# Every reciprocal square root as one GpSimd pow in an attention kernel

## What was changed

The pow of each vector of variances or sums with the exponent -0.5, held in a small tile, is computed by GpSimd. Ln and Exp on ScalarE and the refinement on VectorE are gone, with their semaphores. In a step GpSimd does its low part, then the pow of 4 values per partition for the layernorm, then that of 8 values for the keys, then zt; VectorE keeps one product with the mask and one with the mean. The order of the pieces on GpSimd before the steps is rearranged around the pows.

```diff
@@ -317,7 +311,25 @@
                     nc.gpsimd.tensor_tensor(zTl[:, k, t].rearrange(flat), zT[:, k, t].rearrange(flat),
                                             zTh[:, k, t].rearrange(flat).bitcast(F32), ALU.subtract).then_inc(s_lo, 1)

+            def power(dst, src, ready, n, done):
+
+                pool.wait_ge(ready, n)
+                nc.gpsimd.tensor_tensor(dst, src, mhalf[:, 0:src.shape[1]], ALU.pow).then_inc(done, 1)
+
+            def norm_power(b, i):
+
+                power(ny[:, 8:12], nb[:, 8:12], s_nb, GPB * b + i + 5, s_ny)
+
+            def key_power(b, i):
+
+                g = GPB * b + i
+                if not (isinstance(b, int) and g + 2 < 2):
+                    pool.wait_ge(s_P, g + 1)
+                power(nr[:, i % 2, :], nb[:, 0:8], s_nb, g + 5, s_nr)
+
             pool.dma_start(mask8[:], mask.rearrange("b (p t) -> p b t", p=P)).then_inc(s_mask, 16)
+            nc.gpsimd.memset(mhalf[:], -0.5).then_inc(s_mhalf, 1)
+            pool.wait_ge(s_mhalf, 1)
             pool.wait_ge(s_w1, 16)
             for a in range(2):
                 nc.gpsimd.tensor_copy(vo[:, a, :, P], ident[:, P - 1:P].to_broadcast([P, H])).then_inc(s_vo, 1)
...
@@ -327,6 +339,10 @@
                     low_part(b, i)
                 if has(b, i, 4):
                     g4 = GPB * b + i + 4
+                    norm_power(b, i)
+                if has_keys(b, i):
+                    key_power(b, i)
+                if has(b, i, 4):
                     pool.wait_ge(s_mask, 16)
                     pool.wait_ge(s_lns, g4 + 1)
                     if not (isinstance(b, int) and b < 0):
...
@@ -337,13 +353,21 @@
                                                 nm[:, i % 2, t:t + 1], ALU.mult, ALU.add).then_inc(s_z, 1)
                     nc.gpsimd.tensor_copy(zt[:, i, :, P - 1], mk[:, i % 2, :]).then_inc(s_z, 1)

+            power(qnr[:, 0:B], qnb[:, 0:B], s_lnin, 1, s_lnout)
             step(-1, 0)
+            power(qnr[:, 0:8], qnb[:, 0:8], s_qnb, 1, s_qnr)
+            step(-1, 1)
             low_part(-1, 2)
-            step(-1, 1)
+            power(nr[:, 0, :], nb0[:], s_nb0, 1, s_nr)
             low_part(-1, 3)
-            for i in range(2, GPB):
-                step(-1, i)
+            step(-1, 2)
+            power(qnr[:, 8:16], qnb[:, 8:16], s_qnb, 2, s_qnr)
+            step(-1, 3)
             run_steps(pool, step)
+
+            def part_power(k, n):
+                lo, hi = PARTS[n]
+                power(qnr[:, lo:hi], qnb[:, lo:hi], s_t[f"var{k}"], n + 1, s_t[f"rsq{k}"])

             pool.wait_ge(s_x, 16)
             pool.wait_ge(s_bc, 32)
...
@@ -351,10 +375,12 @@
                                     .to_broadcast([P, B, P]), ALU.add).then_inc(s_xres, 1)

             for n, (lo, hi) in enumerate(PARTS):
-                pool.wait_ge(s_t["res"], n + 1)
+                part_power(1, n)
                 nc.gpsimd.tensor_tensor(xmid[:, lo:hi, :], xres[:, lo:hi, :],
                                         bc_["b_o"].rearrange("p (o d) -> p o d", o=1).to_broadcast([P, hi - lo, P]),
                                         ALU.add).then_inc(s_t["bo"], 1)
+            part_power(2, 0)
+            part_power(2, 1)

             terms = wex[:, 0]
             q = E // 4
...
@@ -381,13 +407,6 @@
             act.dma_start(bc[:], bcast.partition_broadcast(P)).then_inc(s_bc, 16)
             act.dma_start(row[:], rows).then_inc(s_bc, 16)

-            def rsqrt_guess(src, mid, dst, ready, done, n):
-
-                act.wait_ge(ready, n)
-                nc.scalar.activation(mid, src, ACT.Ln).then_inc(done, 1)
-                act.wait_ge(done, 2 * n - 1)
-                nc.scalar.activation(dst, mid, ACT.Exp, scale=-0.5).then_inc(done, 1)
-
             def copy(dst, src, ready, n, done):
                 act.wait_ge(ready, n)
                 nc.scalar.copy(dst, src).then_inc(done, 1)
...
@@ -419,15 +438,6 @@
                         last.then_inc(s_P_last, 1)
                 last.then_inc(s_P, 1)

-            def group_rsqrt(b, i):
-
-                n = GPB * b + i + 5
-                lo, hi = (0 if has_keys(b, i) else 8), (12 if has(b, i, 4) else 8)
-                act.wait_ge(s_nb, n)
-                nc.scalar.activation(nl[:, lo:hi], nb[:, lo:hi], ACT.Ln).then_inc(s_ny, 1)
-                act.wait_ge(s_ny, 2 * n - 1)
-                nc.scalar.activation(ny[:, lo:hi], nl[:, lo:hi], ACT.Exp, scale=-0.5).then_inc(s_ny, 1)
-
             def transposed_copy(b, i):

                 act.wait_ge(s_T, GPB * b + i + 4)
...
@@ -447,22 +457,16 @@

                 if has(b, i, 2):
                     square(b, i)
-                rsqrt_due = has(b, i, 2) or has(b, i, 4)
                 if has(b, i, 1):
-
-                    probabilities(b, i, {5: lambda: group_rsqrt(b, i)} if rsqrt_due else {})
-                elif rsqrt_due:
-                    group_rsqrt(b, i)
+                    probabilities(b, i)
                 if has(b, i, 3):
                     high_part(b, i)
                 if has(b, i, 0) and i == GPB - 1:
                     batch_sums(b)


-            rsqrt_guess(qnb[:, 0:B], qnl[:, 0:B], qny[:, 0:B], s_lnin, s_lnout, 1)
             copy(wproj[:], SA[:, 0:3, :], s_pe0, 1, s_wcopy)
             copy(zlT[:], PY, s_lT, 1, s_lTc)
-            group_rsqrt(-1, 0)

             def square_qk(n):
                 act.wait_ge(s_qk, n + 1)
...
@@ -846,12 +834,6 @@
                 v.tensor_scalar(mean, tmp[:, 4], 0.5, None, ALU.mult)
                 return v.scalar_tensor_tensor(var, tmp[:, 2], factor / P, tmp[:, 3], ALU.mult, ALU.add)

-            def newton(val, guess, tmp, dst, ln):
-
-                ln(v.tensor_tensor(tmp[:, 0], guess, guess, ALU.mult))
-                ln(v.scalar_tensor_tensor(tmp[:, 1], tmp[:, 0], -0.5, val, ALU.mult, ALU.mult))
-                return v.scalar_tensor_tensor(dst, tmp[:, 1], 1.5, guess, ALU.add, ALU.mult)
-
             v.memset(warm[:], 0.0).then_inc(s_warm, 1)
             v.memset(zl[:, :, P - 1], 1.0)

...
@@ -902,13 +883,15 @@

                 def key_sums():
                     dve.wait_ge(s_Ksq, kg + 1)
+                    if not (isinstance(b, int) and kg == 1):
+                        dve.wait_ge(s_nr, kg)
                     return v.tensor_reduce(nb[:, 0:8], ksq[:].rearrange("p (n d) -> p n d", d=DH), AX.X, ALU.add)

                 if lns:

                     dve.wait_ge(s_ctx[i], 16 * (b + 2))
                     if not first_step:
-                        dve.wait_ge(s_ny, 2 * (g + 4))
+                        dve.wait_ge(s_ny, g + 4)
                     dve.wait_ge(s_maskf, 1)
                     if not (isinstance(b, int) and g + 4 < 2):
                         dve.wait_ge(s_z, (TG + 1) * (g + 3))
...
@@ -930,30 +913,11 @@
                     if not (isinstance(b, int) and g + 3 < 2):
                         dve.wait_ge(s_lo, 2 * g + 4)
                     v.tensor_copy(zT[:, (i + 1) % 2], pT[:]).then_inc(s_Tc, 1)
-                if lns or keys:
-                    lo, hi = (0 if keys else 8), (12 if lns else 8)
-                    dve.wait_ge(s_ny, 2 * (g + 5))
-                    dve.wait_ge(s_nb, g + 5)
-                    if keys and not (isinstance(b, int) and g + 2 < 2):
-                        dve.wait_ge(s_P, g + 1)
-
-                    y0, term = nt[:, 0, lo:hi], nt[:, 1, lo:hi]
-                    first = v.tensor_tensor(y0, ny[:, lo:hi], ny[:, lo:hi], ALU.mult)
-                    if lns:
-                        first = v.tensor_tensor(masked[:, 0, :], ny[:, 8:12], mk[:, i % 2, :], ALU.mult)
-                    ln(first)
-                    second = v.scalar_tensor_tensor(term, y0, -0.5, nb[:, lo:hi], ALU.mult, ALU.mult)
-                    if lns:
-                        second = v.scalar_tensor_tensor(masked[:, 1, :], means[:], -1.0, masked[:, 0, :],
-                                                        ALU.mult, ALU.mult)
-                    ln(second)
                 if lns:
-                    v.scalar_tensor_tensor(rs[:, i % 2, :], nt[:, 1, 8:12], 1.5, masked[:, 0, :], ALU.add, ALU.mult)
-                    v.scalar_tensor_tensor(nm[:, i % 2, :], nt[:, 1, 8:12], 1.5, masked[:, 1, :], ALU.add, ALU.mult)\
+                    dve.wait_ge(s_ny, g + 5)
+                    ln(v.tensor_tensor(rs[:, i % 2, :], ny[:, 8:12], mk[:, i % 2, :], ALU.mult))
+                    v.scalar_tensor_tensor(nm[:, i % 2, :], means[:], -1.0, rs[:, i % 2, :], ALU.mult, ALU.mult)\
                         .then_inc(s_lns, 1)
-                if keys:
-                    v.scalar_tensor_tensor(nr[:, ks, :], nt[:, 1, 0:8], 1.5, ny[:, 0:8], ALU.add, ALU.mult)\
-                        .then_inc(s_nr, 1)

                 assert n[0] <= LINKS
                 dve.sem_inc(dv, LINKS - n[0])
...
@@ -1059,9 +1011,7 @@

             def finish_norm(k, n, dst, cols, done):
                 lo, hi = PARTS[n]
-                dve.wait_ge(s_t[f"var{k}"], n + 1)
```

(37 more changed lines are left out.)

## The program it belongs to

```python
def layernorm(x, g, b):
    mu = jnp.mean(x, axis=-1, keepdims=True)
    var = jnp.mean(jnp.square(x - mu), axis=-1, keepdims=True)
    return (x - mu) * jax.lax.rsqrt(var + LN_EPS) * g + b

def rmsnorm(x, gamma):
    n = jnp.linalg.norm(x, axis=-1, keepdims=True) * x.shape[-1] ** (-0.5)
    return x / jnp.maximum(n, RMS_EPS) * gamma
...
    xn = layernorm(x, ln_x_g, ln_x_b)          # the context
    ln = layernorm(latents, ln_l_g, ln_l_b)
    q = ln @ W_q
    kv = jnp.concatenate([xn @ W_kv, ln @ W_kv], axis=1)
    ...
    qn = rmsnorm(q, q_gamma) * SCALE
    kn = rmsnorm(k, k_gamma)
    sim = jnp.einsum('bhid,bhjd->bhij', qn, kn)
    sim = jnp.where(full_mask[:, None, None, :], sim, neg)
    attn = jax.nn.softmax(sim.astype(jnp.float32), axis=-1).astype(sim.dtype)
    out = jnp.einsum('bhij,bhjd->bhid', attn, v)
...
x = x + _L0_xattn_ref(ctx_1024, _layernorm(x, axis=-1), mask_BxS2_bk0, ...)
x = x + _L0_attn_ref(_layernorm(x, axis=-1), ...)
x = x + _L0_ffn_ref(_layernorm(x, axis=-1), ...)
```

## The kernel as it stood

| what | value |
| --- | --- |
| median of 3 runs | 142.28 us (142.03 to 144.03) |
| span of the profiled execution | 141.2 us |
| TensorE busy | 124.3 us (88%) |
| VectorE busy | 108.0 us (77%) |
| ScalarE busy | 91.6 us (65%) |
| GpSimd busy | 60.8 us (43%) |
| DVE stt at L844, x17 | mean 816 ns (0.17 us each at 11.50 and at 27.53 us, 1.35 us at 64.70) |
| DVE zT copy at L932, x14 | mean 692 ns |
| POOL copy of 128x4 at L338 | 0.19 us |
| Ln at L427 with its like, x18 | 215 ns each; ScalarE idles 15.0 us before them, 13.7 of that for nb of L926 |
| chain that ended last | DVE 41%, PE 27%, issue 16%, ACT 7%, POOL 1% |

### Its profile

One profiled execution on the slowest core, in us unless ns is written; L12 is line 12 of the kernel. 1 busy time (PEld: TensorE's weight loads), 2 busy tenths in 40 slices (PEclk: granted clock), 3 DMA queues, 4 the chain that ended last, 5 costly groups with the idle time before them and its releaser, 6 DMA issues.

```text
span 141.2 us, 2871 instructions
## 1 busy us (share of the span) xinstructions
PE 124.3 (88%) x718; PEld 98.1 (69%) x718; DVE 108.0 (77%) x485; ACT 91.6 (65%) x265; POOL 60.8 (43%) x127
## 2 busy tenths in 40 slices
PE   5949799998998988899989799889699998689981
PEld 2238575686887876797788598778599996455550
DVE  1295787879999999799999799999563468683890
ACT  3024758996686876976966977968897924132290
POOL 3001345452745836747638549449357022000070
PEclk9995999999999999999999999999999999999998
DMA  3970100102102022021021134000000000000002
GB/s 70 303 265 0 45 31 17 62 0 77 63 13 79 3 71 75 2 74 62 13 74 41 33 100 122 0 0 0 0 0 5 2 0 0 0 0 0 7 0 74
DMA packets 5020, 6.30 MB, mean 45 GB/s; under 512 B 385, under 2 KB 2705, under 8 KB 5010
## 3 DMA queue, kind: packets, MB, share of 16 engines
q1 hardware_dynamic: 4832, 5.97, 12.9%
q10 hardware_dynamic: 146, 0.20, 0.8%
q0 software_dynamic: 32, 0.01, 0.0%
HBM read 5.92 MB, written 0.26 MB: 44 GB/s over the span
## 4 chain that ended last, share of the span: by engine, by line
DVE 41%; PE 27%; issue 16%; ACT 7%; DMA 4%; DVEq 1%; POOL 1%; ACTq 0%; POOLq 0%
DVE stt L844 9%; DVE bst L838 7%; PE pY L721 5%; DMA xin<-x 4%; DVE stt L841 3%; ACT prob L415 2%; ACT wex L543 2%; DVE stt L845 2%; PE pT L811 2%; DVE mk L915 2%; PE pS L654 1%; DVE nb L847 1%; DVE masked L947 1%; PE pS L577 1%; DVE zl L878 1%
## 5 line engine op out<-in xcount | busy, mean ns | idle before, releaser
L415 ACT ACTIVATE prob<-pS,guard,nr 128x128 f32<-128x128 f32 x128 | 48.0, 468 | 0.2 <-PE pS L615 0.2
L336 POOL TENSOR_SCALAR zt<-xctx,rs,nm 128x127 f32<-128x127 f32 x64 | 29.2, 466 | 40.2 <-DVE nm L952 32.8
L721 PE MATMUL pY<-prob,zt 128*128 128x256 f32 x128 | 30.8, 383 | 1.5 <-ACT y L443 1.5
L721 PEld LDWEIGHTS pY<-prob,zt 128*128 128x128 f32 x128 | 23.0, 190 | 4.7 <-ACT y L443 1.3
L317 POOL TENSOR_TENSOR zTl<-zT,zTh 128x256 fp32r<-128x256 f32 x32 | 22.7, 729 | 6.5 <-ACT zTh L439 6.5
L597 PE MATMUL pK<-wproj,zT 128*128 128x128 f32 x128 | 18.2, 285 | 4.5 <-DVE zT L932 4.5
L597 PEld LDWEIGHTS pK<-wproj,zT 128*128 128x128 f32 x128 | 15.6, 191 | 7.7 <-DVE zT L932 4.7
L611 PE MATMUL pS<-qwh,zTh 128*128 (+1 forms) x64 | 18.9, 306 | 0.0
L612 PE MATMUL pS<-qwl,zTh 128*128 (+1 forms) x64 | 17.4, 282 | 0.0
L615 PE MATMUL pS<-qwh,zTl 128*128 (+1 forms) x64 | 15.8, 288 | 0.0
L844 DVE SCALAR_TENSOR_TENSOR stt<-bst 128x4 f32<-128x4 f32 x17 | 13.9, 816 | 0.1
(11 more groups left out here) (210 smaller groups left out, 202.1 us busy)
## 6 DMA issues: line engine op xcount, KB each, us to landing
xctx<-ctx SPq DMA_DIRECT2D x16, 256.0 KB, 3.1
wexp<-experts SPq DMA_DIRECT2D x1, 512.0 KB, 5.2
w<-later SPq DMA_DIRECT2D x1, 324.0 KB, 5.5
w<-first SPq DMA_DIRECT2D x1, 259.0 KB, 5.5
xin<-x SPq DMA_DIRECT2D x1, 256.0 KB, 5.3
out<-xmid SPq DMA_DIRECT2D x1, 256.0 KB, 2.3
bc<-bcast ACTq DMA_DIRECT2D x1, 196.0 KB
w1b<-second SPq DMA_DIRECT2D x1, 128.0 KB, 5.6
```

Source lines behind the costliest of these rows:

```text
L336: nc.gpsimd.tensor_scalar(zt[:, i, t, 0:P - 1], xctx[:, i, t, 0:P - 1], rs[:, i % 2, t:t + 1], nm[:, i % 2, t:t + 1], ALU.mult, ALU.add).t ...
L415: last = nc.scalar.activation(prob[:, k, n // H, (n % H) * P:(n % H + 1) * P], pS[k % 2][:, n, :], ACT.Exp, bias=guard[:, 0:1], scale=nr[: ...
L721: last = mm(pY[:, 0:H * P], zt[:, i, t, :], prob[:, i, t, :], start=(i == 0 and t == 0), stop=(i == GPB - 1 and t == TG - 1))
```

## Timing with the edit

Change in run time: +8.1%.

The changed kernel took 156.66 us (median of 4 runs, 153.83 to 158.39) against 142.54 us of the kernel before on the same occasion. The ratio is 1.081, with a 95% interval of 1.070 to 1.092: slower by 8%. In two of the four runs, the profiled one among them (158.19 us), TensorE's granted clock stood lower than in the others (0.945 of full speed over the span against 0.989 and 0.955); the ratio leaves those two out.

A forecast was written before the change was run, and what follows sets the result against it. The prediction took the POOL–VectorE loop through zt, zTl, nb and the root to bound the step. From 142.3 us it subtracted 4 (about fourteen steps) and 2 (roots outside the loop): about 136 us, range 131 to 146.

The forecast's parts named there:

- What bounds the step: Four-tile step: the loop zt, zTl, held stt, nb, root, zt sets 5.5 us; zt can start 0.4 us earlier, counted 0.3.
- the duration of the pow: The two pows on POOL in each step, 128x4 and 128x8: estimated at 0.4 and 0.6 us, without a measured row.
- Its own condition: Step gain holds if the first pow takes under 0.45 us and both together under about 1.1 us.
- The way to the other side: Pow of 1 us or more delays zt 0.8 us per step: about 154 us; chance of slower by over 2%: 0.23.
- Tail: After L1058, the bare root takes 1.17 us, four times; one pow and two hops take perhaps 0.7 us.
- six places outside the steps: Roots in the tail (four), latents and queries: 0.4 us gained each, 2.5 us, of which 2 counted.
- its fear for this part: Tail, if a pow takes 1 us or more: 0.3 us lost, four times.
- Start: Latents and queries at the start: bare roots like the tail's, each expected to gain 0.4 us.

## Looking back

### Why the prediction was wrong

**Main cause.** The kernel became slower by 8% because a pow on GpSimd is slow: 1.01 us for 128x4 and 1.64 us for 128x8. Two of them in each step of four tiles bring GpSimd's work to 1.42 + 1.00 + 1.64 + 1.80 + 0.19 us, about 5.9 us with overlaps, in a step that had taken 5.48 us. GpSimd, which idled 2.1 us per step before, became the limit (busy for 48.17 of 50 us), and the step grew to 6.14 us. With each pow replaced by a product of 0.20 us at the same place, the kernel took 133.63 us against 142.99 us before, with steps of 4.97 us. With the pows in the steps alone it took 151.81 us; with those outside the steps alone 146.86 us.

**What bounds the step: right.** The prediction read a loop of zt, zTl, a VectorE instruction held until zTl ends, nb, the root, and zt again, with TensorE 0.46 us behind as the next limit. From this it forecast 0.3 us less per step for short pows, 5.2 us instead of 5.5, and 136 us in all. The product in place of the pow, shorter than the pows it had assumed, gave 4.97 us and 133.6 us, with TensorE busy for 96% of the time from 52 to 100 us.

**The step that failed: the duration of the pow.** No row of the profile before had one. The prediction took 0.4 and 0.6 us, and had nothing nearer than a copy of 128x4 at 0.19 us. Measured were 1.01 and 1.64 us, and 0.71 us for 128x2. Its own condition, the first under 0.45 us and both together under 1.1 us, was missed by more than a factor of two: 2.65 us together. The neighbours on the same engine could not tell: GpSimd's subtraction over 128x256 takes 0.73 us, so by its rate eight columns should be nearly free, and a product of 128x8 did take 0.20 us. A pow costs about 0.16 us for each column (0.63 us more for four more columns) on top of about 0.38 us, an estimate from the two sizes that gives 0.69 us for two columns, where 0.71 was measured.

**The way to the other side: the right one, with too low a chance, and partly lucky in its number.** The prediction's case against itself said that a pow of 1 us or more, two in series, would delay zt by 0.8 us in each step and bring the kernel to 154 us. Zt came 0.66 us later per step, and the two runs without the lower clock took 153.83 and 155.14 us. That the number agrees so well is partly luck: it charged 0.8 us to about fourteen steps and 1.2 us to the tail, while the profiled execution lost 7.3 us in eleven steps, nothing in the tail, and the rest in a start of which it said nothing. With this unmeasured duration as the only hinge of the forecast, the range should have reached over both outcomes.

**Tail: the sign of a single root was right, the gain was nil.** The prediction counted 0.4 us for each of six places outside the steps. In the tail the first root did shrink, from 1.17 to 0.82 us, and the four together by 1.85 us, near the 0.4 us each that it had said. But VectorE's zl took 1.00 and 0.92 us instead of 0.60 in the two halves of the second layer, beside GpSimd's xmid, which the change had put behind the pow. With pows outside the steps only, the part behind the last zt took 40.0 us against 40.2; where the rest of the gain went was not followed up. And its fear for this part, 0.3 us lost four times, did not come true either, because a pow of 128x2 is shorter than 1 us.

**Start: not foreseen.** The prediction expected a gain for latents and queries. With pows outside the steps only, the start lost 3.3 us. Most of that went with the order of work on GpSimd: the pow of the latents' key norms stood in GpSimd's program behind a zt that was not yet due, though its input had been ready 5 us earlier, and ScalarE waited 3.06 us for it. With this pow alone moved ahead of that zt, the kernel took 144.26 us instead of 146.86 (ratio to the kernel before 1.008, with an interval of 1.002 to 1.015, instead of 1.032). The place does harm together with the duration: with products of 0.20 us in the order of the changed kernel, ScalarE waited 1.38 us there, and the fifth zt started at 38.48 us, earlier than the 40.79 of the kernel before. The pows of the steps lengthen the start as well, as the first groups take them too: with those alone the fifth zt came 2.8 us later. Besides, the queries' pow (1.64 us where the old root took 1.2) leaves TensorE a longer gap: it was busy for 1.52 of the 4 us from 14 to 18 in the profiled execution after, and 3.16 before. There the granted clock then stood at 0.50, TensorE's lower level of 1.2 GHz, from 22 to 30 us, and the run took 158.2 us where two others took 153.8 and 155.1. The gap and the fall stand side by side in two profiled executions with such a pow, but that the one caused the other is not shown: two other profiled executions had the same pow, with TensorE busy for 2.31 us (pows outside the steps only) and 2.71 us (key pow behind zt) of those 4, and the clock stood at 1.00 from 22 to 30 us in both.

**Another order in the step: worse.** Putting the key pow behind zt took it out of the way of zt, and the kernel took 167.03 us. The pow also frees the tile of sums for VectorE and gives ScalarE its scales: VectorE waited 14.5 us and ScalarE 15.6 us for it in the 50 us from 50 to 100, and GpSimd itself idled 1.25 us per step. So the place in front of zt was the better one of the two; no other order was tried. The step is set by GpSimd's work plus what it must wait in its loop with VectorE (about 0.2 us a step in the changed kernel, 1.25 us here).

### What to carry to other kernels

Moving small work to an idle engine is worth what its instruction takes there, so one instruction that no trace has timed should be measured alone before it is put in a loop; the duration of another operation of the same size on the same engine says little. An idle time of 2.1 us per step on that engine is the budget for all that is moved, and once it is spent, that engine sets the length of the step. When work moves to an in-order engine, look at what stands in front of it in that program, at the start above all: a result that is needed early can be held there by a long instruction that is not due (3.06 us of ScalarE's time here, for a pow of 1.64 us).

### What the runs showed of the hardware

GpSimd's float32 pow took 0.71 us for 128x2, 1.01 for 128x4 and 1.64 for 128x8, about 0.16 us for each further column; its product of 128x4 or of 128x8 took 0.20 us either way.

Not every GpSimd instruction with two inputs holds VectorE. Beside the subtraction that makes zTl, VectorE's short instructions of two inputs ended only with it, as in the kernel after, where zTl ended at 70.99 us:

```profile
69.46 1.55 DVE L833 SCALAR_TENSOR_TENSOR stt<-stt 128x4 f32<-128x4 f32 x1
69.57 1.42 POOL L311 TENSOR_TENSOR zTl<-zT,zTh 128x256 fp32r<-128x256 f32 x2
```

Two inputs are not needed for it: in the kernel before, VectorE's instruction with one tile as input at L926 took 0.65 us instead of 0.17 beside a zTl (102.93 to 104.34 us):

```profile
102.93 1.41 POOL L317 TENSOR_TENSOR zTl<-zT,zTh 128x256 fp32r<-128x256 f32 x2
103.03 0.65 DVE L926 TENSOR_SCALAR nb<-nb 128x8 f32<-128x8 f32 x1
```

But rs, with two inputs, took its usual 0.16 us at 66.10 while the key pow ran (66.04 to 67.68). The Trainium skill, GPSIMD Engine Reference, section 1 (Specifications), says that the interfaces to SBUF are shared with VectorE, with contention for VectorE's instructions that have two SBUF inputs or run in a 2-port perf mode. The trace agrees for zTl and VectorE's instruction of two inputs (1.55 us instead of 0.16); whether the one at L926 ran in such a mode, no run shows. Beside the pow, which reads only 8 columns of each of its two inputs in 1.64 us, the trace shows no such effect.
